# The second factor of two VectorE products is read from SBUF instead of from a PSUM copy

### What is the reference?

```python
h = x
for i, (W, b) in enumerate(zip(Ws, bs)):        # W0 (128, 32*32), W1 (128, 64*32), W2 (1, 64*32)
    O, H = W.shape[0], h.shape[1]
    z = jnp.einsum('bhd,bmd,ohm->bod', h, x, W.reshape(O, H, F))
    z = jax.nn.relu(z + b[None, :, None])
    if i < n_layers - 1:
        half = O // 2
        h, direct = (z[:, :half, :], z[:, half:, :])
    else:
        direct = z
    directs.append(direct)
return jnp.sum(jnp.concatenate(directs, axis=1), axis=-1)   # float32, (512, 129)
```

### What does the change do?

ACT's copy of the field tile into PSUM is gone, with its semaphore. DVE's layer 0 product and the stacked product take their second input from the SBUF tile `xn[..., X4, :]`. The 4-column result at the very end gets a small PSUM tensor of its own.

```diff
-        fields4 = psum("fields4", [P, CHUNK])
+        z2_picked = psum("z2_picked", [P, 4])
...
             def layer0(n, i):
                 dve.wait_ge(xn_loaded[i % XN_RING], near_loads(i))
-                dve.wait_ge(fields4_ready, i)
-                multiply(n, xn[:, i % XN_RING, NEAR:, :], fields4[:, :])
+                multiply(n, xn[:, i % XN_RING, NEAR:, :], xn[:, i % XN_RING, X4, :])
...
-                    dve.tensor_tensor(first_stack[:, :], xn[0:FIELDS, 1, STACK, :], fields4[0:FIELDS, :],
+                    dve.tensor_tensor(first_stack[:, :], xn[0:FIELDS, 1, STACK, :], xn[0:FIELDS, 1, X4, :],
                                       ALU.mult).then_inc(stack_prod_ready, 1)
...
-                    dve.tensor_tensor(spare[rows, :], xn[rows, (i + 1) % XN_RING, STACK, :], fields4[rows, :],
-                                      ALU.mult).then_inc(stack_prod_ready, 1)
+                    dve.tensor_tensor(spare[rows, :], xn[rows, (i + 1) % XN_RING, STACK, :],
+                                      xn[rows, (i + 1) % XN_RING, X4, :], ALU.mult).then_inc(stack_prod_ready, 1)
...
-            def copy_fields(i):
-
-                if i > 1:
-                    act.wait_ge(stack_prod_ready, i)
-                act.wait_ge(xn_loaded[i % XN_RING], near_loads(i))
-                act.activation(fields4[:, :], xn[:, i % XN_RING, X4, :], ACT.Copy).then_inc(fields4_ready, 1)
...
-            copy_fields(1)
...
-                    if j == 2 and i + 2 <= last:
-                        copy_fields(i + 2)
```

More of the change, by code:

```diff
@@ L142, in cin_kernel @@
         w_lo_ready = sem("w_lo_ready")
-        fields4_ready = sem("fields4_ready")
         prod_ready = sem("prod_ready")
@@ L348, in _ @@
             pe.wait_ge(z2_ready, 1)
-            pe.matmul(fields4[:, 0:4], z2[:, :], pick_bs[:, :], start=True, stop=True).then_inc(z2_final, 1)
+            pe.matmul(z2_picked[:, :], z2[:, :], pick_bs[:, :], start=True, stop=True).then_inc(z2_final, 1)
             turn(1, pairs + 2)
@@ L588, in _ @@
             act.wait_ge(z2_final, 1)
-            act.activation(res[:, :, P:P + 1], fields4[:, 0:4].rearrange("p (r a) -> p r a", a=1),
+            act.activation(res[:, :, P:P + 1], z2_picked[:, :].rearrange("p (r a) -> p r a", a=1),
                            ACT.Copy).then_inc(res_ready, 1)
```

### Where does the old version spend its time?

How to read it: one execution, slowest core, us unless ns; L and a number is a source line. 1 busy time by engine, 2 the same in 40 slices (tenths; PEclk the granted TensorE clock), 3 DMA queues, 4 the chain that set the end, 5 groups by cost and what they waited for, 6 DMA issues and landing times.

```text
span 531.0 us, 5421 instructions
## 1 busy us (share of the span) xinstructions
PE 509.7 (96%) x1886; PEld 345.9 (65%) x1886; DVE 457.9 (86%) x341; ACT 444.4 (84%) x542; POOL 474.5 (89%) x163
## 2 busy tenths in 40 slices
PE   2898999999999999999999999999999999999995
PEld 1255666766667766676777667676766767676674
DVE  2869899898999899898999989899998989999752
ACT  1667999899898989989898998989899898998940
POOL 0366999999999999999999999999999999999880
PEclk9899999999999999999999999999999999999999
DMA  8954534255553435554243555424454542442000
GB/s 307 361 199 195 194 122 183 114 204 197 207 197 114 159 136 207 199 207 188 103 159 155 209 199 207 172 99 160 175 207 197 198 163 101 168 183 90 0 1 20
DMA packets 13275, 88.40 MB, mean 166 GB/s; under 512 B 2113, under 2 KB 4289, under 8 KB 5185
## 3 DMA queue, kind: packets, MB, share of 16 engines
q1 hardware_dynamic: 13248, 88.06, 43.0%
HBM read 87.79 MB, written 0.26 MB: 166 GB/s over the span
## 4 chain that ended last, share of the span: by engine, by line
PE 88%; ACT 3%; DVE 2%; DMA 2%; issue 2%; POOL 0%; SPq 0%; DVEq 0%
PE acc L241 29%; PE acc L259 17%; PE acc L247 17%; PE acc L246 17%; PE u L282 3%; DMA xn<-in_x_near 2%; DVE prod L358 2%; PE acc L255 1%; PE acc L252 1%; PE acc L251 1%; PE acc L320 1%; ACT hi L496 1%; ACT h L521 1%; POOL lo L486 0%; ACT h L535 0%
## 5 line engine op out<-in xcount | busy, mean ns | idle before, releaser
L486 POOL TENSOR_TENSOR lo<-prod,hi 128x1536 fp32r<-128x1536 f32 (+1 forms) x156 | 468.6, 3054 | 21.2 <-ACT hi L496 21.1
L496 ACT ACTIVATE hi<-prod 128x1536 fp32r<-128x1536 f32 (+1 forms) x156 | 200.7, 1304 | 39.2 <-DVE prod L358 36.8
L246 PE MATMUL acc<-hi,w_hi 128*128 128x512 f32 x403 | 221.2, 549 | 0.0
L241 PE MATMUL acc<-prod,w1s 128*128 128x512 f32 x336 | 165.9, 595 | 2.6 <-issue 1.5
L358 DVE TENSOR_TENSOR prod<-xf,h 128x2048 f32<-128x2048 f32 x64 | 146.3, 2285 | 24.4 <-PE acc L259 22.6
L247 PE MATMUL acc<-hi,w_lo 128*128 128x512 f32 x403 | 158.7, 394 | 0.0
L358 DVE TENSOR_TENSOR prod<-xn,h 128x2048 f32<-128x2048 f32 x64 | 129.6, 2026 | 7.3 <-PE acc L259 4.1
L259 PE MATMUL acc<-lo,w_hi 128*128 128x512 f32 x403 | 119.3, 395 | 0.6 <-POOL lo L486 0.6
L246 PEld LDWEIGHTS acc<-hi,w_hi 128*128 128x128 f32 x403 | 76.0, 189 | 48.1 <-issue 36.9
L247 PEld LDWEIGHTS acc<-hi,w_lo 128*128 128x128 f32 x403 | 76.0, 189 | 48.0 <-issue 37.3
L259 PEld LDWEIGHTS acc<-lo,w_hi 128*128 128x128 f32 x403 | 76.1, 189 | 19.4 <-POOL lo L486 1.1
(11 more groups left out here) (52 smaller groups left out, 271.1 us busy)
## 6 DMA issues: line engine op xcount, KB each, us to landing
xn<-in_x_near SPq DMA_DIRECT2D x31, 1536.0 KB, 6.2
xf<-in_x_far SPq DMA_DIRECT2D x32, 1024.0 KB, 6.3
xt<-in_x_cols SPq DMA_DIRECT2D x16, 128.0 KB, 5.7
xn<-in_x_near SPq DMA_DIRECT2D x2, 768.0 KB, 8.2
w1s<-in_w SPq DMA_DIRECT2D x2, 512.0 KB, 13.9
w0a<-in_w_straight SPq DMA_DIRECT2D x1, 320.0 KB, 3.0
w0b_res<-in_w_mirrored SPq DMA_DIRECT2D x1, 320.0 KB, 3.3
out<-w0b_res SPq DMA_DIRECT2D x1, 258.0 KB, 2.5
```

The source lines that it names most:

```text
L241: mm = pe.matmul(acc[:, :], w[t], prod[:, place, t, :], start=closes[0] and t == parts, stop=closes[1] and not parts and t == GROUP - 1)
L246: pe.matmul(acc[:, :], w_hi[t], hi[:, place, t, :], start=False, stop=False)
L486: pool.tensor_tensor(lo[:, place, some, :], prod[:, place, some, :], hi[:, place, some, :].bitcast(F32), ALU.subtract).then_inc(lo_ready, 1)
L496: act.activation(hi[:, n % RING, some, :], prod[:, n % RING, some, :], ACT.Copy).then_inc(hi_ready, 1)
```

### How long did it take before?

| | before |
|---|---|
| median time | 533.04 us (2 runs, 533.04 to 533.04) |
| the profiled execution, its time | 533.04 us |
| its span in the trace | 531.0 us |
| PE matmul busy | 509.7 us (96%) |
| DVE busy | 457.9 us (86%) |
| ACT busy | 444.4 us (84%) |
| POOL busy | 474.5 us (89%) |
| chain that ended last | PE 88%, ACT 3%, DVE 2% |

### What happened to the run time?

Slower: a run takes 11.3% more time than it did.

| | before | after |
|---|---|---|
| median time | 533.04 us | 593.14 us (2 runs, 592.72 to 593.56) |
| ratio to before | | 1.1135, 95% interval 1.1083 to 1.1187 |
| span of the profiled execution | 531.0 us | 591.7 us |
| PE matmul busy | 509.7 us | 528.4 us |
| DVE busy | 457.9 us | 550.8 us |

The kernel is 11.4% slower. No computing instruction was added, one was taken out of each chunk, and still DVE is busy 93 us longer and POOL 73 us longer.

What follows compares the result with a forecast made beforehand. PE was taken to set the time, with POOL almost without room. POOL's pause of 2.96 us a chunk, less about 0.35 us slack, 2.6 us times 30, added 78 us: 611 us; predicted 612 us, range 570 to 648.

Steps and rivals of the forecast that it cites:

- the main term, POOL's pause: POOL stands still during DVE's two moved products, 2.28 + 0.68 = 2.96 us a chunk; less about 0.35 us slack, +78 us.
- PE sets the time, POOL has almost no room: From 100 to 500 us PE is busy in every microsecond and POOL in 96 to 99 of each 100.
- The copy's removal gains 0 to 1 us: Taking 31 copies of 602 ns off ACT, 89 to 90% busy, gains 0 to 1 us, as the end doesn't hang on them.
- The products' own length does not change: DVE's two moved products, 2.28 and 0.68 us a chunk, keep their own length with the second input in SBUF.
- If DVE also waits for POOL, near 640 us: DVE waits for POOL's running instruction (half of 3.5 us, then a whole one): 14.5 us a chunk become about 19.
- If the two share the path more finely, 570 us: DVE and POOL share the SBUF read path more finely than by whole instructions: 570 us; no separate chance given.
- No contention, 533 us: Rival: DVE and POOL don't contend at this size, PE stays full, time stays at 533 us; within 2% given 0.11.

### Why was the prediction right?

It forecast 612 us, with a range of 570 to 648; 593.14 us were measured. The direction and the mechanism held; the main term, POOL's pause, was sized a fifth too high.

**The main cause.** DVE's instructions with both inputs in SBUF and POOL's subtractions, which read SBUF, shut each other out for a whole instruction, and POOL had almost no room. In one chunk DVE's product ended 2.15 us after the POOL instruction that it had found running, and POOL's next one took 4.46 us in place of 2.40. That this is the cause is shown by two runs of one execution each, beside a kernel before that stayed within 530.78 to 534.12 us: with the copy kept in place but both inputs of DVE's products in SBUF the kernel took 593.06 us, so the operand is the cause and not the copy; with POOL only writing, 76 to 78 of each 100 us, in place of its subtraction the changed kernel took 532.61 us, and DVE's two products fell from 3312 and 2914 ns back to 2296 and 690 ns.

**PE sets the time, POOL has almost no room** (PE busy 100 of 100 us, POOL 96 to 99). Right for the kernel before: PE stayed busy in all 100 us, and the time at 532.61 us, when POOL only wrote. It decided the sign: a loss on POOL went through to the end after 12.4 us of idle time were used up, near the 10.5 us (0.35 us times 30) that the sum took for it. In the kernel after POOL is busy in all of each 100 us from 100 to 500, and PE in 91 to 93.

**The copy's removal gains 0 to 1 us.** Right: 593.14 us without the copy, 593.06 us with it.

**The products' own length does not change.** Right: 2296 and 690 ns with both inputs in SBUF beside a POOL that doesn't read it.

**POOL stands still for 2.96 us a chunk, the sum of both products, +78 us after its slack.** This is the mis-sized term. POOL's subtractions took 72.5 us more in all, 2.42 us for each of 30 chunks. POOL loses less than DVE's instruction lasts, as one chunk shows (2.06 us for a product of 2.28, 0.44 for one of 0.68), and as the products alone show: 60.1 us over 31 products of layer 0 is 1.94 us each, 11.6 us over 30 stacked ones 0.39 us (the latter from the longest of ten executions). Some 0.3 us of each product is not paid; why is open. 72.5 less 12.4 us of idle time gives the measured 60.

**If DVE also waits for POOL, near 640 us.** The sum was off: 14.5 us, half of 3.5 and a whole 3.5 make 19.75 us a chunk, not about 19, which by the forecast's 15.7 us a chunk and 30 chunks gives some 655 us, outside its range. DVE did wait, but by 1.0 and 2.2 us a chunk, 3.3 together, and not by 5.25. In the chunk looked at, what stands between the two products is POOL's 1024-column instruction of 2.4 us. With one tile a chunk taken out of POOL's work the neighbour became one of 1536 columns, the stacked product's mean rose to 3903 ns, DVE was busy 99.5 of 100 us and the kernel took 608.88 us: that way to a longer time is real. With DVE's work cut by some 28 us instead, the kernel took 591.41 us, DVE's waits grew by nearly as much, and a chunk took 17.59 us, against 17.60 in the kernel after. So in the kernel after POOL with its pauses is the limit, and DVE with its waits (98 to 99 of 100 us) lies just under it.

**If the two share the path more finely, 570 us.** It fell: by sharing, the stacked product of 0.68 us would take 1.4 us at most, and in the kernel after it took from 2862 to 3551 ns.

**No contention, 533 us** (given 0.11, as the chance of a time within 2%). It fell. What the rows of before said about it was little, since no DVE instruction there had two SBUF inputs while POOL ran.

Layer 0's product alone costs 43 us (576.08 us, POOL 86% of the chain that ended last), the stacked one alone some 6.5 us (539.66 us). Together they cost 60, 10 more than the sum. Most of that stands in POOL's row: its subtractions took 60.1 us longer with layer 0's product alone and 72.5 with both, and in both kernels POOL was busy in all of each 100 us from 100 to 500. So the 12.4 us that the stacked product added found no idle time and went to the end, while alone it met a POOL with 21.2 us of idle time. PE's clock, granted at 0.971 on the mean in the kernel after and at 0.992 with layer 0's product alone, can hardly be a cause of it where POOL never idles.

### What carries over to other kernels?

A copy of an operand into PSUM that looks useless may be what keeps DVE off the reads that POOL needs: before taking it out, list for each DVE instruction how many inputs lie in SBUF while POOL reads there, and ask what slack POOL has. The price is paid twice, once as POOL's pause (nearly the length of DVE's instruction) and once as DVE's wait (the rest of POOL's running one), so a short DVE instruction behind a long POOL one suffers most (here 0.68 us of work took 2.91). Both stand in the trace as busy time: compare an instruction's mean with that of the same shape elsewhere, as idle time and releasers don't show it.

### What did the runs show that was not expected?

Less work for POOL made the kernel slower: 608.88 against 593.14 us with 30 of POOL's subtractions cut from 1024 to 512 columns. The stacked product then stood a microsecond longer, 3903 against 2914 ns.

PE's clock fell now and then, though PE had become less busy. In the kernel after, PE idled 2.13 us for `acc1`, and then ran four matmuls in 3.37 us, which took 1.88 us in the kernel before; from 226 to 229 us the granted clock was 0.50, the lower of its two levels (1.2 GHz), and over the whole kernel the mean fell from 0.995 to 0.971. The timeline of the kernel after, PE, and then its busy time by stretch, where the fall shows:

```profile
225.35 3.37 PE L240 MATMUL acc<-prod,w1s 128*128 128x512 f32 x4 [2.13 <-ACT h L533]
```

```profile
226.00:229.00 3.00, 3.00 (x6) 1.35 (x5) 2.98 (x3) 2.16 (x4) 3.00 (x2) 0.50 0.98 418
```

Being off the limit is not enough for it. With layer 0's product alone on SBUF, PE was not the limit either (busy 94 to 95 of 100 us), its longest wait from 100 to 500 us was 1.3 us, and the clock stood at 1.00 in each 100 us; in the kernel after the longest wait there was 2.4 us.

With the stacked product alone on SBUF the same kernel took anything from 534.01 to 541.69 us, and 553.36 us once, while the kernel before beside it stayed within 530.78 to 534.12 us. Within the longest one, the only one profiled, the product took from 690 to 3532 ns, so the two engines met differently from chunk to chunk. That they also meet differently from one execution to the next would explain the spread; this is argued and not shown.
